# The polynomials of a Runge-Kutta stage as one prefix scan, and a copy of the state in PSUM

**Profiler page.** One profiled execution on the slowest core, in us unless ns is written; L12 is line 12 of the kernel. 1 busy time (PEld: TensorE's weight loads), 2 busy tenths in 40 slices (PEclk: granted clock), 3 DMA queues, 4 the chain that ended last, 5 costly groups with the idle time before them and its releaser, 6 DMA issues.

```text
span 710.0 us, 42054 instructions; the slowest of 8 cores (705.4 to 710.0 us)
## 1 busy us (share of the span) xinstructions
PE 604.9 (85%) x16006; PEld 524.6 (74%) x16006; DVE 555.8 (78%) x3864; ACT 291.8 (41%) x1634; POOL 356.7 (50%) x1487
## 2 busy tenths in 40 slices
PE   7899764688989889888888889999999988989773
PEld 3346543587888888878878788898998878878661
DVE  4564758889888988987778788888888999897645
ACT  2455242334646435633343444443334434433211
POOL 4579784555554544555545554445445555452310
PEclk9999755555555555555555555555555555555557
DMA  6930000000000000000000000000000000000000
GB/s 160 323 115 2 1 1 2 4 5 4 5 5 5 5 5 5 4 5 5 5 5 5 4 5 6 4 5 6 4 5 5 5 5 4 5 5 12 1 1 8
DMA packets 4734, 13.49 MB, mean 19 GB/s; under 512 B 946, under 2 KB 2290, under 8 KB 4404
## 3 DMA queue, kind: packets, MB, share of 16 engines
q1 hardware_dynamic: 4384, 10.60, 5.0%
q10 hardware_dynamic: 148, 0.20, 0.1%
HBM read 10.54 MB, written 0.26 MB: 15 GB/s over the span
## 4 chain that ended last, share of the span: by engine, by line
DVE 35%; PE 27%; ACT 13%; issue 8%; POOL 1%; DVEq 0%; POOLq 0%; ACTq 0%
PE s_ps L1495 11%; ACT r_th L1390 8%; DVE r_rec L1718 8%; DVE r_rec L1707 7%; DVE r_th_mid L1693 5%; PE s_ps L1514 5%; DVE r_rec L1699 4%; ACT r_sq L1393 3%; DVE c_diff L1766 2%; PE s_ps L1584 2%; PE s_ps L2154 2%; ACT c_n L1458 2%; PE s_ps L1623 2%; PE s_ps L2192 1%; DVE c_n_in L1761 1%
## 5 line engine op out<-in xcount | busy, mean ns | idle before, releaser
L1495 PE MATMUL s_ps<-r_th,w_c_mid 128*128 128x2 bf16 x2048 | 177.3, 170 | 52.6 <-ACT r_th L1390 51.7
L1390 ACT ACTIVATE r_th<-r_rec 128x4 f32<-128x4 f32 x512 | 105.1, 205 | 245.8 <-DVE r_rec L1718 241.3
L1495 PEld LDWEIGHTS s_ps<-r_th,w_c_mid 128*128 128x128 bf16 x2048 | 136.0, 104 | 81.7 <-ACT r_th L1390 73.2
L1337 POOL TENSOR_TENSOR r_scaled<-r_coef,r_rec 128x8 f32<-128x8 f32 x512 | 102.3, 200 | 173.7 <-DVE r_rec L1707 89.9
L1495 PE MATMUL s_ps<-r_th,w_c_hi 128*128 128x2 bf16 x2048 | 166.8, 165 | 0.0
L1514 PE MATMUL s_ps<-hidden,w_hh_hi 128*128 128x2 bf16 x1536 | 145.6, 165 | 3.4 <-DVE hidden L1743 3.3
L1350 POOL TENSOR_TENSOR r_rec<-r_scaled,r_rec 128x8 f32<-128x8 f32 x512 | 104.7, 204 | 81.9 <-POOL r_scaled L1337 19.5
L1514 PE MATMUL s_ps<-hidden,w_hh_mid 128*128 128x2 bf16 x1536 | 145.4, 165 | 0.0
L1495 PEld LDWEIGHTS s_ps<-r_th,w_c_hi 128*128 128x128 bf16 x2048 | 141.6, 107 | 0.4
L1514 PE MATMUL s_ps<-c_h_mid,w_hh_hi 128*128 128x2 bf16 x1536 | 134.7, 165 | 0.0
L1495 PE MATMUL s_ps<-r_th_mid,w_c_hi 128*128 128x2 bf16 x2048 | 126.9, 166 | 0.5 <-DVE r_th_mid L1693 0.2
(11 more groups left out here) (343 smaller groups left out, 1559.2 us busy)
## 6 DMA issues: line engine op xcount, KB each, us to landing
l_w<-in_w_gate_up SPq DMA_DIRECT2D x1, 1408.0 KB, 18.6
g_w_f<-in_gate_w SPq DMA_DIRECT2D x1, 768.0 KB, 7.3
g_w_f<-in_up_w SPq DMA_DIRECT2D x1, 768.0 KB, 9.2
g_w_f<-in_down_w SPq DMA_DIRECT2D x1, 768.0 KB, 11.4
g_ih<-in_w_ih SPq DMA_DIRECT2D x1, 768.0 KB, 13.3
c_w<-in_w_hh SPq DMA_DIRECT2D x1, 768.0 KB, 15.3
l_qkv<-in_w_qkv SPq DMA_DIRECT2D x1, 768.0 KB, 20.4
l_w<-in_w_down SPq DMA_DIRECT2D x1, 704.0 KB, 20.3
```

The costliest lines, as they stand in the source:

```text
L1337: TT(scaled[:], coef[:, i], h_i, ALU.mult).then_inc(scaled_ready, 1)
L1390: nc.scalar.activation(th[:], q, ACT.Tanh).then_inc(tanh_ready, 1)
L1495: return nc.tensor.matmul(out[:, n * B:(n + 1) * B], w[:, m, n * P:(n + 1) * P], x[:, m], start=False, stop=True, skip_group_check=True)
```

**Old kernel.**

| | before |
|---|---|
| median of 3 runs | 711.82 us (710.64 to 711.85) |
| span of the profiled execution | 710.0 us |
| TensorE, weight loads | 604.9 us (85%), 524.6 us (74%) |
| VectorE | 555.8 us (78%), 3864 instructions |
| ScalarE | 291.8 us (41%), 1634 instructions |
| GpSimd | 356.7 us (50%), 1487 instructions |
| chain that ended last | VectorE 35%, TensorE 27%, ScalarE 13%, issue 8% |

**Reference program.**

```python
def _derivative(q, p, drive, coupling, bias):
    i_couple = jnp.tanh(q) @ coupling.T
    dq = q - q ** 3 / 3.0 - p + drive + i_couple + bias
    dp = EPSILON * (q + ALPHA - BETA * p)
    return (dq, dp)

def _rk4_step(q, p, drive, coupling, bias):
    dq1, dp1 = _derivative(q, p, drive, coupling, bias)
    dq2, dp2 = _derivative(q + 0.5 * DT * dq1, p + 0.5 * DT * dp1, drive, coupling, bias)
    dq3, dp3 = _derivative(q + 0.5 * DT * dq2, p + 0.5 * DT * dp2, drive, coupling, bias)
    dq4, dp4 = _derivative(q + DT * dq3, p + DT * dp3, drive, coupling, bias)
    q_next = q + DT / 6.0 * (dq1 + 2 * dq2 + 2 * dq3 + dq4)
    p_next = p + DT / 6.0 * (dp1 + 2 * dp2 + 2 * dp3 + dp4)
    return (jnp.clip(q_next, -CLAMP, CLAMP), jnp.clip(p_next, -CLAMP, CLAMP))
```

**Change tried.** A stage's two polynomials become one `tensor_tensor_scan` over eight places for each of the four numbers of a partition: the running value is multiplied by the place of `q_record` and the place of `terms` is added. The constants among the places are written once. GpSimd fills in the two places that depend on h. `state` is made twice: into a bank of PSUM, from which tanh reads, and into SBUF, spread over four places of the next record. Square is gone, and the products of the feed-forward layer go to the banks of the gates of the same tile. In VectorE's order `third` stands behind the tanh rest, and the scan directly behind that rest.

```diff
...
-        rec = sb("r_rec", [P, RECORDS, SLOTS, W])
+        first = sb("r_first", [P, RECORDS, 2, W, STEPS])
+        later = sb("r_later", [P, 6, 2, W, STEPS])
+        fourth = sb("r_fourth", [P, W, STEPS])
+        terms = sb("r_terms", [P, 8, W, STEPS])
+        last_q, third_pair = sb("r_last_q", [P, W]), sb("r_third", [P, 2, W])
         coef = sb("r_coef", [P, 4, 2, W])
         scaled = sb("r_scaled", [P, 2, W])
         lowest_q, lowest_h = sb("r_lowest_q", [P, W]), sb("r_lowest_h", [P, W])
-        th, sq = sb("r_th", [P, W]), sb("r_sq", [P, W])
+        th = sb("r_th", [P, W])
...
-        FIELD_BANK, RZ_BANK, N_BANK, GATE_BANK, UP_BANK = 0, 2, 4, 6, 7
-        gate_ps, up_ps = (ps[:, b, 0:FC * N].rearrange("p (c n) -> p c n", c=FC) for b in (GATE_BANK, UP_BANK))
-        down_ps = ps[:, GATE_BANK, 0:2 * N].rearrange("p (c n) -> p c n", c=2)
+        FIELD_BANK, RZ_BANK, N_BANK, Q_BANK = 0, 2, 4, 7
+        q_ps = ps[:, Q_BANK, 0:W]
+        def gate_ps(tile):
+            return ps[:, RZ_BANK + tile % 2, 0:FC * N].rearrange("p (c n) -> p c n", c=FC)
+        def up_ps(tile):
+            return ps[:, N_BANK + tile % 2, 0:FC * N].rearrange("p (c n) -> p c n", c=FC)
+        def down_ps(tile):
+            return ps[:, N_BANK + tile % 2, 0:2 * N].rearrange("p (c n) -> p c n", c=2)
+        def pair(t, i):
+            return (first[:, row(t)] if i == 0 else later[:, t % 2 * 3 + i - 1])[:, :, :, AT_H]
+        def h_record(t, i):
+            return first[:, row(t), 0] if i == 0 else fourth[:] if i == 4 else later[:, t % 2 * 3 + i - 1, 0]
+        def q_record(t, i):
+            return first[:, row(t), 1] if i == 0 else later[:, t % 2 * 3 + i - 1, 1]
+        def terms_of(t, i):
+            return terms[:, 2 * i + t % 2]
...
-                h_i = rec[:, row(t), q_at(i) + 1, :].unsqueeze(1).broadcast_to([P, 2, W])
-                if i > 0:
-                    pool.wait_ge(sum_ready, 4 * t + i)
-                elif t > 0:
-                    pool.wait_ge(h_clipped, t)
-                if t or i:
-                    pool.wait_ge(terms_ready, 4 * t + i)
-                TT(scaled[:], coef[:, i], h_i, ALU.mult).then_inc(scaled_ready, 1)
+                h_i = h_record(t, i)[:, :, AT_H].unsqueeze(1).broadcast_to([P, 2, W])
+                out = terms_of(t, i)[:, :, AT_H:AT_Q + 1:AT_Q - AT_H].rearrange("p w k -> p k w")
                 if i == 0:
                     if t > 0:
-                        pool.wait_ge(clipped, t)
-                    pool.wait_ge(scaled_ready, 4 * t + 1)
-                    q_pair = rec[:, row(t), q_at(0), :].unsqueeze(1).broadcast_to([P, 2, W])
+                        pool.wait_ge(h_clipped, t)
+                    TT(out, coef[:, i], h_i, ALU.mult).then_inc(terms_ready, 1)
                 else:
+                    pool.wait_ge(sum_ready, 4 * t + i)
+                    pool.wait_ge(terms_ready, 4 * t + i)
+                    TT(scaled[:], coef[:, i], h_i, ALU.mult).then_inc(scaled_ready, 1)
                     if i == 3:
                         pool.wait_ge(third_ready, t + 1)
-                    pool.wait_ge(state_ready, 4 * t + i)
-                    pool.wait_ge(scaled_ready, 4 * t + i + 1)
-                    first = THIRD if i == 3 else q_at(0)
-                    q_pair = rec[:, row(t), first:q_at(i) + 1:q_at(i) - first, :]
-                TT(rec[:, row(t), base_at(i):base_at(i) + 2, :], scaled[:], q_pair, ALU.add).then_inc(terms_ready, 1)
+                    elif t > 0:
+                        pool.wait_ge(clipped, t)
+                    pool.wait_ge(scaled_ready, 3 * t + i)
+                    TT(out, scaled[:], third_pair[:] if i == 3 else pair(t, 0), ALU.add).then_inc(terms_ready, 1)
                 if i == 1:
                     if t > 0:
                         pool.wait_ge(run_third_ready, t)
-                    TT(run[:], rec[:, row(t), q_at(1):q_at(1) + 2, :], rec[:, row(t), q_at(0):q_at(0) + 2, :], ALU.subtract)\
-                        .then_inc(run_ready, 1)
+                    pool.wait_ge(q_ready, 4 * t + 1)
+                    TT(run[:], pair(t, 1), pair(t, 0), ALU.subtract).then_inc(run_ready, 1)
...
+            pool.memset(terms[:], 0.0).then_inc(places_ready, 1)
+            pool.memset(first[:, :, 1, :, 0:4:2], 0.0).then_inc(places_ready, 1)
+            pool.memset(first[:, :, 1, :, 4:8:2], 1.0).then_inc(places_ready, 1)
+            pool.memset(later[:, :, 1, :, 0:4:2], 0.0).then_inc(places_ready, 1)
+            pool.memset(later[:, :, 1, :, 4:8:2], 1.0).then_inc(places_ready, 1)
             for i, a in enumerate(A):
-                pool.memset(coef[:, i, 0], 3 * EPSILON * a).then_inc(coef_ready, 1)
-                pool.memset(coef[:, i, 1], 3 * EPSILON * BETA - (1 / a if i == 3 else 0)).then_inc(coef_ready, 1)
+                kept = {0: 1, 3: 1 / 3}.get(i, 0)
+                pool.memset(coef[:, i, 0], kept - EPSILON * BETA * a).then_inc(coef_ready, 1)
+                pool.memset(coef[:, i, 1], 3 * EPSILON * a).then_inc(coef_ready, 1)
+            pool.wait_ge(places_ready, 1)
+            for i, a in enumerate(A):
+                kept = {0: 1, 3: 1 / 3}.get(i, 0)
+                pool.memset(terms[:, 2 * i:2 * i + 2, :, 0:4:2], -a / 3).then_inc(places_ready, 1)
+                pool.memset(terms[:, 2 * i:2 * i + 2, :, 5:6], a + kept).then_inc(places_ready, 1)
...
-                q = rec[:, row(t - 1), LAST, :] if i == 0 and t > 0 else rec[:, row(t), q_at(i), :]
+                q = q_ps if t or i else q_record(0, 0)[:, :, AT_H]
                 nc.scalar.activation(th[:], q, ACT.Tanh).then_inc(tanh_ready, 1)
-                if i == 0 and t > 0:
-                    act.wait_ge(clipped, t)
-                nc.scalar.activation(sq[:], rec[:, row(t), q_at(i), :], ACT.Square).then_inc(sq_ready, 1)
...
+                if t or i:
+                    pe.wait_ge(q_ready, 4 * t + i)
                 pe.wait_ge(tanh_ready, 4 * t + i + 1)
...
-                if tile > 0:
-                    pe.wait_ge(added_ready, tile)
+                if tile > 1:
+                    pe.wait_ge(h_ready, (tile - 1) * TILE)
                 pe.wait_ge(a_ready, tile + 1)
-                for w, out, signal in ((gate_w, gate_ps, gate_done), (up_w, up_ps, up_done)):
+                for w, out, signal in ((gate_w, gate_ps(tile), gate_done), (up_w, up_ps(tile), up_done)):
...
-                if tile > 1:
-                    pe.wait_ge(h_ready, (tile - 1) * TILE)
+                pe.wait_ge(added_ready, tile + 1)
...
-            def cubic(t, i):
-                dve.wait_ge(sq_ready, 4 * t + i + 1)
-                STT(out=rec[:, row(t), cube_at(i), :], in0=sq[:], scalar=-3.0 - (1 / A[3] if i == 3 else 0),
-                    in1=rec[:, row(t), q_at(i), :], op0=AD, op1=M).then_inc(cube_ready, 1)
-            def sums(t, i):
-                dve.wait_ge(cube_ready, 4 * t + i + 1)
+            def polynomials(t, i):
+                if i:
+                    dve.wait_ge(q_ready, 4 * t + i)
+                elif t:
+                    dve.wait_ge(clipped, t)
+                else:
+                    dve.wait_ge(places_ready, PLACES)
                 dve.wait_ge(terms_ready, 4 * t + i + 1)
-                first = THIRD + 1 if i == 3 else q_at(0) + 1
-                STT(out=rec[:, row(t), sum_at(i):sum_at(i) + 3:2, :],
-                    in0=rec[:, row(t), cube_at(i):change_at(i) + 1:2, :], scalar=-A[i] / 3,
-                    in1=rec[:, row(t), base_at(i):first + 1:first - base_at(i), :], op0=M, op1=AD).then_inc(sum_ready, 1)
+                nc.vector.tensor_tensor_scan(
+                    h_record(t, i + 1).rearrange("p w s -> p (w s)"), q_record(t, i).rearrange("p w s -> p (w s)"),
+                    terms_of(t, i).rearrange("p w s -> p (w s)"), 0.0, M, AD).then_inc(sum_ready, 1)
             def state(t, i):
@@ -1715,27 +1729,34 @@
                 dve.wait_ge(field_ready, 4 * t + i + 1)
                 if i > 0:
                     dve.wait_ge(sum_ready, 4 * t + i + 1)
-                STT(out=rec[:, row(t), q_at(i + 1), :], in0=field(t, i), scalar=A[i], in1=rec[:, row(t), sum_at(i), :], op0=M,
-                    op1=AD).then_inc(state_ready, 1)
+                total = h_record(t, i + 1)[:, :, AT_Q]
+                STT(out=q_ps, in0=field(t, i), scalar=A[i], in1=total, op0=M, op1=AD).then_inc(state_ready, 1)
+                if i == 3:
+                    STT(out=last_q[:], in0=field(t, i), scalar=A[i], in1=total, op0=M, op1=AD).then_inc(q_ready, 1)
+                else:
+                    spread = [P, W, STEPS // 2]
+                    STT(out=q_record(t, i + 1)[:, :, 1:STEPS:2], in0=field(t, i).unsqueeze(2).broadcast_to(spread),
+                        scalar=A[i], in1=total.unsqueeze(2).broadcast_to(spread), op0=M, op1=AD).then_inc(q_ready, 1)
             def clipped_q(t):
-                dve.wait_ge(state_ready, 4 * t + 4)
```

(52 more changed lines are left out.)

**Predicted.** The prediction took a 1.01 us loop around VectorE, ScalarE and TensorE to bound each stage, with a second chain of nearly equal length. Gains and losses, 26 - 10 - 7 + 11, about 20 us, gave 691 us, range 674 to 709.

**Outcome.** Run time went up by 3.1%.

The changed kernel takes 734.68 us (median of 4 runs, 732.0 to 735.45), the kernel before beside it 711.72 us (710.64 to 711.85): 1.0307 times as long, 95% interval 1.0288 to 1.0326, 23.0 us. The prediction was 691 us.

A forecast was written before the change was run, and what follows sets the result against it.

The forecast's parts named there:

- tanh out of PSUM: Tanh in the stage loop, reading PSUM: 154 instead of 205 ns, 0.05 us in each of 512 stages, 26 us at most.
- the stages after a clip: Stages that Square, waiting for the clip, made longer than 1.01 us: they give back perhaps 8 to 12 us.
- the second state update: On VectorE, free in three stages of four; in the fourth it delays the tanh rest 0.05 to 0.1 us, 6 to 13 us.
- stages with feed-forward products: Stages where TensorE has little idle time: perhaps half of the gain is lost there, some 7 us.
- stays but for its tanh: The 1.01 us loop of state update, tanh, tanh rest and products around three engines stays; only tanh changes, by 0.05 us.
- The chain of Square, cubic and sums: Second chain beside the loop, nearly as long, also ending at the state update: it leaves the critical path.
- The scan takes 0.2 to 0.25 us and fits: Scan over 32 elements on VectorE fits a gap of some 0.4 us while VectorE waits for the products.
- The banks cost nothing: On TensorE, the wait of the gates' bias products for the sum of the feed-forward costs nothing.
- The strongest way to a longer kernel: In-order VectorE: two state writes plus a slow scan cost 0.07 us net a stage, near 725 us; chance of slower 0.13.

**Why the prediction was wrong.**

The prediction was 691 us (674 to 709), a gain of 20 us: 26 for tanh out of PSUM, 11 for the stages after a clip, less 10 for the second state update and 7 for stages with feed-forward products. The kernel took 734.7 us.

It said that the stage is one loop, state update, tanh, tanh rest, products, and that the loop "stays but for its tanh". That step failed. The second state update reads the bank into which TensorE adds, so TensorE's products got a second wait, and that wait lies in the loop. The sum has no term for it and gives no reason for leaving it out. The awaited update was done 0.13 us before tanh in the stage shown, and still the first weight load came 0.11 us after tanh's end, where it came 0.05 us after it in the kernel before. Over all 512 stages the medians are the same 0.11 and 0.05 us.

The main cause is the order of TensorE's two waits. With them swapped in the changed kernel, tanh first, it took 715.5 us, not 734.7: 19.2 of the 23.0 us lost. With one such early wait put into the kernel before, and nothing else, that took 736.3 us, not 712.2. The wait written second becomes an instruction of its own on TensorE's sequencer, 51 ns long, ahead of the first weight load. In the changed kernel that was the wait for tanh, the late one.

Why the waits must be two: the two engines would otherwise be in PSUM bank 0 at once. The Trainium skill, "PSUM — Partial Sum Buffer", section "PSUM bank collisions raise a hardware error", says that two engines may not be in one bank and quadrant (32 partitions) at a time, whatever the addresses, and that semaphores have to guard it by bank and quadrant. No run here left this wait out, so that it is needed was not measured.

Point by point:

- Tanh from PSUM would save 0.05 us a stage, 26 us at most. The mechanism was right, the term too large: 205 ns became 171 ns, and the state update into PSUM took 170 ns, not 162. The two gained 26 ns, 13 us at most. The 154 ns that it was read from belong to another instruction of ScalarE, and that one took 168 ns itself in the changed kernel.
- The chain of Square, cubic and sums leaves the critical path: right, none of it is in the chain after. That the stages after the clip at the end of a step, longer than the rest, thereby give back 8 to 12 us: wrong. With the scan but without the copy in PSUM the kernel took 712.6 us against 712.2, and these stages stayed at 1.05 us. What keeps them long is again an order of two waits, now on VectorE. In `state`, the update of the first stage waits for the polynomials and then for TensorE's products (`field_ready`); the other three have the products first. Before, the sums came last there, and the update followed 34 ns after their end. The change made the polynomials early and left the order. In the chain of the changed kernel with TensorE's waits swapped, DVEq L1729 is an instruction of VectorE's sequencer, the wait for the products ahead of the first update; the second update below is that of the next stage:

```profile
341.98 0.10 PE s_ps L1508 x3
342.07 0.03 issue
342.10 0.02 DVEq L1729
342.12 0.04 issue
342.16 0.18 DVE s_ps L1733
...
342.59 0.53 PE s_ps L1508 x12
343.12 0.02 issue
343.15 0.18 DVE s_ps L1733
```

The update starts 0.11 us after the last product in the stages after a clip and 0.04 us after it in those that end at the second and fourth update (medians of this kernel; the scan had ended more than 0.2 us before). In the chain above it is 0.09 and 0.03 us. Swapping these two waits could be worth 0.07 us in 128 stages, 9 us: an estimate from these medians, since no run did it.

- In the stages that end at the third update GpSimd took the old chain's place: its six instructions between the first scan of a step and the third take 1.66 us one behind the other, so the third scan starts late, and the stage grew from 1.01 to 1.06 us. Without GpSimd's multiplication by 1/3, which leaves a part of the computation out, the changed kernel with swapped waits fell from 715.5 to 711.5 us. These two kernels were measured on different chips; against the kernels before beside them the difference is 4.8 us.
- The scan takes 0.2 to 0.25 us and fits: right in its length, 219 ns, and it fits in three stages of four. The Trainium skill, "DVE: opcode table, instruction layouts, handler registers and perf-mode slots", section "Datapath and trigger behaviour", has it at half throughput. No run here tests that: the scan on 32 elements took 219 ns and a `scalar_tensor_tensor` on 16 elements 165 ns, and they differ in length too.
- The second update is free on VectorE in three stages of four, and costs 0.05 to 0.1 us in the fourth: with the waits swapped, the stages after a clip take 1.03 us, not more than the 1.05 us of before. This cost was not seen there. It was seen where the old polynomials stayed, and through Square, which then waits for the second update and the clip: with the copy in PSUM but without the scan, TensorE's waits in the good order, the kernel took 721.8 us and these stages 1.10 us.
- Stages with feed-forward products would lose half of tanh's gain, 7 us: not measured by itself in any run.
- The banks cost nothing: right, 712.9 us with the move alone.
- The strongest way to a longer kernel was put in VectorE, which works in order, with 725 us. The kernel did become longer, but through TensorE.

What stays open: the changed kernel with swapped waits and without the multiplication has medians of 1.03, 0.98, 1.03 and 0.96 us, 0.07 us a step less than the 4.07 us of before, 9 us in 128 steps, and took only 1.5 us less than it. By the means, which go with the time, the stages that end at the third update take 0.03 us more than before (1.08 against 1.05) and the other three kinds together 0.04 us less. The difference between medians and means sits in stages far above the median, which were not taken apart. The order of VectorE's two waits, above, was left as it was in every run.

**What to carry to other kernels.**

When an instruction of the critical loop needs two waits, write the one that comes last first, and check in the trace that it is the releaser named at the instruction. On TensorE two experiments show this; on VectorE the traces agree, without an experiment. Ask the question again after every change that makes one of two awaited things early, as the scan did. A copy of a result that another engine makes "for free" can cost if it reads a PSUM bank that a third engine writes next, since a wait is added to that engine. And when two chains through different engines are of nearly equal length, shortening one shows only up to the next one: add up what each engine has between two points of the loop before counting a gain.

**What was not expected of the hardware.**

- One more wait, for something reached 0.13 us before the other one, made TensorE's first weight load start 0.06 us later (0.11 instead of 0.05 us after tanh's end). The order of two waits in the program was worth 19.2 us of 734.7.
- The same tanh on the same shape took 171 ns from PSUM and 205 ns from SBUF, while the state update into PSUM took 170 ns and into SBUF 162 ns.
- TensorE stood still with nothing to wait for that the profile shows. The pauses look like this, in the changed kernel's timeline:

```profile
600.83 0.18 PE L1529 MATMUL s_ps<-hidden,w_hh_mid 128*128 128x2 bf16 x1 [0.99 <-issue]
```

Between 100 and 684 us the changed kernel has 8 such pauses of 0.25 us or more, 5.5 us in all, the kernel before with one more wait 8 (4.8 us), the swapped one 2 (0.9 us), the swapped one without the multiplication 3 (1.0 us), and the kernel before, the scan alone, the banks alone and the copy without the scan none (each on its slowest core). On all 8 cores the first two kernels have 4 to 8 each and the others 0 to 3. So they are most frequent where the early wait stands first, and may be part of its price. What they wait for, no row shows.
